# Sums of squares of heads 0 to 5 from three bfloat16 parts, in a new place of TensorE's order

## The chip, the cores and the metric

The kernel runs on one core of a Trainium2 chip. A core has a matrix engine (TensorE, PE in the profile; its weight loads are PEld), a vector engine (VectorE, DVE), an activation engine (ScalarE, ACT), a general engine (GpSimd, POOL) and a queue that issues transfers (SyncE, SP). Each engine works through its own list of instructions in order and waits on counters, called semaphores, that other engines raise. The working memory is SBUF, which all engines read and write; the results of TensorE land in PSUM, eight banks of 512 float32 per partition. The metric is the device time of one execution in microseconds (us), lower is better.

## The reference, cut to what matters

Sixteen images become 576 tokens of 256 numbers, which pass one layer of attention with eight heads and one layer of experts. The change lies in the attention:

```
Q, K, V = proj(Wq), proj(Wk), proj(Wv)            # 8 heads, 256 wide
A1 = Q1 . K1 * scaling ;  A2 = Q2 . K2 * scaling   # two halves of 128
attn = softmax(A1) - lam * softmax(A2)
O = attn @ V
rms = sqrt(mean(O * O, axis=-1) + EPS)             # per token and head
O = O / rms * rms_scale * (1 - LAMBDA_INIT)
out = concat(O) @ Wo.T
```

The mean of O * O needs, for every token and head, a sum over 256 squares, which lie on 128 partitions and in 2 chunks. A sum over partitions is done by TensorE, as a product with a column of ones.

## The kernel before, in words

The attention works in 16 units: a unit is one head and half of the tokens (288), so head `u // 2`. Scores are taken in groups of 108 tokens. All five engines follow an order that is written out by hand, in a function `step(s)` of each engine. In step s TensorE makes the projections of unit s+1 (four blocks of 128 rows, `project`), turns the attention weights of unit s-1 (`attn_transpose`), multiplies them with the tokens (`attend`), makes the scores of unit s+1 (`scores`), projects the output of an earlier head (`output_tile`, tiles 0, 1, 2 in odd steps and 3, 4 in even ones) and multiplies the attended tokens with the value weights (`values` of unit s-1). Nearly every product is three products of rounded halves (`mm3`, L418 to L420), since float32 operands are split into a rounded part ("hi", made by ACT) and the rest ("lo", made by DVE or POOL).

Steps 4 to 11 are a loop of two rounds of four steps; steps 0 to 3 stand before it, 12 to 14 and a tail behind it.

The sums of squares of a head are made in the odd step s for head (s-3)//2, that is for units s-3 and s-2, and run through four engines:

- ACT squares the two chunks of a unit's output (`sq`, L999) in the step after `values`.
- POOL adds the two chunks (`add_squares`, L1818), which gives `sqs`, 128 partitions by 288 tokens, float32.
- TensorE multiplies `sqs`, as the stationary operand, with a column of ones, one product for each of the five token tiles (`sum_squares`, L572). A float32 product is two records in the trace, each with its weight load: ten for one head. Before the change this stands between the transposes and the last projection of the step (`square_sums`).
- DVE scales the sums (`mean_squares`, L1353), POOL raises them to the power -1/2 (`rinv`, L1837), and DVE adds the output tiles times `rinv` to the tokens (`add_tile`, L1337).

Two banks tie this to TensorE again: tiles 0 and 2 of an output use bank 6, so tile 2 waits until tile 0 has been added; tiles 1 and 3 share bank 7 with the sums, so tile 1 waits for `mean_squares`.

In one step DVE's list is: subtract the row maximum (`subtract_max`, L1310; both inputs in SBUF), row sum (L1315), reciprocal, lambda scale, `ax_lo` (L1358, the rest of the attended tokens, from PSUM, which `values` waits for), additions and row maximum of the next scores (L1300, L1304), and `o_lo` (L1365, which the projections of a later step wait for, since they reuse the bank). POOL's list is: in even steps the rest of the next head's query and key weights (`qks`, 1024 wide, L1768), in odd steps the rest of the value weights and of the output weights (`vs`, `os`, 512 wide, L1768) and `rinv`; then in all steps the weighing of the attention (L1810, L1814) and `add_squares`.

## Time and profile before

| | |
|---|---|
| three runs | 318.57 us median, 318.38 to 320.24 |
| the profiled execution | 318.38 us |
| its span, first to last instruction | 316.6 us |
| TensorE busy | 301.1 us, 95% |
| VectorE busy | 224.0 us, 71% |
| ScalarE busy | 166.7 us, 53% |
| GpSimd busy | 152.5 us, 48% |
| mean granted TensorE clock | 0.998 |

The page gives each engine's busy time, then the span in 40 slices. The chain of waits follows the work that ended last back to the start and lists what it ran through. A timeline gives start, duration, engine, line, operation and tiles; "[0.56 <-ACT sq L999]" behind a row says that the engine stood idle for 0.56 us before it until that instruction of ACT ended. In these rows TensorE's instructions overlap, so what one of them costs is the distance to the next start, not its duration.

The attention steps 1 to 14 lie between about 42 and 178 us. A pair of an even and an odd step takes 19.8 us. Step 10 is at 128.97 to 137.92 us, step 11 at 137.92 to 148.82 us, and the trace repeats this pattern in the pairs before it.

### The profile page before, as it was taken

The numbers are of one execution on the slowest core, as the hardware profiler recorded it, in microseconds if no ns is written. First come the engines' busy times: TensorE is split into PE (matmuls) and PEld (weight loads), VectorE is DVE, ScalarE is ACT, GpSimd is POOL, SyncE is SP. The second block draws the span as 40 slices with busy tenths as digits, with TensorE's granted clock in tenths as the row PEclk, the third lists the DMA queues.
The fourth block names the chain that finished last, engine by engine and source line by source line (L and its number), as shares of the span: only waits on it lengthen the run. The fifth ranks groups of instructions, "written<-read, shape, count | busy, mean of one in ns | idle before, by whom it ended". The sixth has DMA issues, their size and how long they took to land.

```text
span 316.6 us, 6583 instructions
## 1 busy us (share of the span) xinstructions
PE 301.1 (95%) x2295; PEld 288.3 (91%) x2295; DVE 224.0 (71%) x530; ACT 166.7 (53%) x374; POOL 152.5 (48%) x167
## 2 busy tenths in 40 slices
PE   6998999999999999999999999999988999999983
PEld 6888989999999999999999999889977999999972
DVE  2987587677577675777788866788859888885325
ACT  3852647555665556655555532456535788663300
POOL 2372327756956569465663665418701432222313
PEclk9999999999999999999999999999999999999999
DMA  7931697070430704306045001003421222220052
GB/s 245 309 114 51 185 285 299 6 267 5 140 136 0 275 1 137 137 0 207 1 162 211 29 0 36 0 2 118 149 68 37 68 83 69 68 70 34 35 162 78
DMA packets 17816, 33.85 MB, mean 107 GB/s; under 512 B 2780, under 2 KB 11548, under 8 KB 16764
## 3 DMA queue, kind: packets, MB, share of 16 engines
q1 hardware_dynamic: 16572, 30.21, 29.3%
q0 software_dynamic: 1216, 3.28, 2.8%
q8 instruction: 16, 0.26, 0.3%
q14 instruction: 12, 0.10, 0.1%
HBM read 26.91 MB, written 6.57 MB: 106 GB/s over the span
## 4 chain that ended last, share of the span: by engine, by line
PE 77%; DVE 12%; DMA 4%; issue 2%; ACT 2%; POOL 1%; SPq 1%; POOLq 0%; DVEq 0%
PE ps L418 18%; PE ps L419 16%; PE ps L420 16%; PE ps L826 7%; PE ps L549 6%; PE ps L520 5%; PE ps L572 2%; PE ps L428 2%; PE ps L815 2%; DMA region<-in_x 2%; DMA ygot<-result_scratch 1%; PE ps L779 1%; PE ps L534 1%; DMA result_scratch<-yrow,slot 1%; DVE bns L1218 1%
## 5 line engine op out<-in xcount | busy, mean ns | idle before, releaser
L1894 POOL DMA_INDIRECT result_scratch<-yrow,slot x16 | 18.5, 1155 | 53.9 <-DVE yrow L1708 53.9
L931 ACT ACTIVATE oT<-ps,cst 128x288 fp32r<-128x288 f32 x32 | 16.0, 501 | 45.0 <-PE ps L420 45.0
L418 PE MATMUL ps<-hT,qks 128*128 128x288 f32 x128 | 39.3, 307 | 0.0
L419 PE MATMUL ps<-hT,qks 128*128 128x288 f32 x128 | 37.7, 295 | 0.0
L420 PE MATMUL ps<-hT,qks 128*128 128x288 f32 x128 | 37.7, 294 | 0.0
L931 ACT ACTIVATE qkT<-ps 128x288 f32<-128x288 f32 x64 | 25.9, 411 | 18.0 <-PE ps L420 18.0
L1818 POOL TENSOR_TENSOR sqs<-sq 128x288 f32<-128x288 f32 x16 | 13.0, 810 | 40.9 <-ACT sq L999 40.8
L1657 DVE TENSOR_TENSOR weu<-we,weu 128x704 fp32r<-128x704 f32 x32 | 27.3, 888 | 0.6
L1810 POOL TENSOR_TENSOR prob<-prob,rsum 108x648 f32<-108x648 f32 x15 | 19.0, 1268 | 13.1 <-DVE rsum L1325 12.9
L418 PE MATMUL ps<-weu,xcol 128*128 128x352 f32 x64 | 24.9, 389 | 0.4 <-DVE xcol L1684 0.3
L1337 DVE SCALAR_TENSOR_TENSOR hx<-ps,rinv,hx 128x256 f32<-128x256 f32 (+1 forms) x40 | 18.6, 477 | 9.2 <-PE ps L420 7.1
L418 PE MATMUL ps<-os,oT 128*128 128x256 f32 (+1 forms) x80 | 24.4, 305 | 0.0
L418 PEld LDWEIGHTS ps<-hT,qks 128*128 128x128 f32 x128 | 24.0, 188 | 0.2
L419 PEld LDWEIGHTS ps<-hT,qks 128*128 128x128 f32 x128 | 24.1, 188 | 0.0
L420 PEld LDWEIGHTS ps<-hT,qks 128*128 128x128 f32 x128 | 24.0, 188 | 0.0
L1365 DVE SCALAR_TENSOR_TENSOR oT<-ps,cst,oT 128x288 fp32r<-128x288 f32 x32 | 16.6, 517 | 10.5 <-ACT sq L999 10.4
L549 PE MATMUL ps<-aT,xg 108*128 108x108 f32 (+1 forms) x192 | 23.6, 273 | 0.0
L826 PE MATMUL ps<-we,ehT 128*128 128x256 f32 (+3 forms) x96 | 23.6, 381 | 0.0
L1768 POOL TENSOR_TENSOR qks<-qk_raw,qks 128x1024 fp32r<-128x1024 f32 (+1 forms) x8 | 21.5, 2685 | 3.9 <-ACT qks L931 3.9
L428 PE MATMUL ps<-ones 128*128 128x128 f32 x158 | 21.5, 290 | 1.6 <-DVE mv L1199 1.6
L549 PEld LDWEIGHTS ps<-aT,xg 108*128 108x128 f32 (+1 forms) x192 | 22.9, 191 | 0.1
L419 PE MATMUL ps<-os,oT 128*128 128x256 f32 (+1 forms) x80 | 22.4, 280 | 0.0
(203 smaller groups left out, 950.4 us busy)
## 6 DMA issues: line engine op xcount, KB each, us to landing
we<-in_wexp SPq DMA_DIRECT2D x8, 1088.0 KB, 5.6
qk_raw<-in_wqk SPq DMA_DIRECT2D x8, 512.0 KB, 7.6
slot_scratch<-zero SPq DMA_DIRECT2D x1, 2064.0 KB, 10.9
xrow<-slot_scratch SPq DMA_DIRECT2D x16, 129.0 KB, 2.0
v_raw<-in_wv SPq DMA_DIRECT2D x8, 256.0 KB, 2.8
o_raw<-in_wo SPq DMA_DIRECT2D x8, 256.0 KB, 3.0
region<-in_x SPq DMA_DIRECT2D x4, 384.0 KB, 5.7
r<-in_w SPq DMA_DIRECT2D x5, 256.0 KB, 2.8
```

The source lines that it names most:

```text
L418: nc.tensor.matmul(o, lhs[0], rhs[0], start=first, stop=False)
L419: nc.tensor.matmul(o, lhs[0], rhs[1], start=False, stop=False)
L420: return nc.tensor.matmul(o, lhs[1], rhs[0], start=False, stop=last)
L428: nc.tensor.matmul(ps[:, bank, 0:P], ones[:, :], ones[:, :], start=True, stop=True)
L549: l = nc.tensor.matmul(ps[:, k, GRP * g:GRP * g + n], xg[0:n, GRPS * (u % 2) + g, P * k:P * k + P], aT[0:n, GRP * g:GRP * g + n], start=Tr ...
L826: l = nc.tensor.matmul(ps[:, 6, 0:D], ehT[0:m, j % 2, c, :], we[0:m, part(e * EW + UPW + c * D, D)], start=c == 0, stop=c == HCH - 1)
L931: return nc.scalar.activation(o, i, ACT.Copy, scale=scale)
L1337: V.scalar_tensor_tensor(h[0:n, t, :], ps[0:n, bank, 0:D], rinv[0:n, t:t + 1], h[0:n, t, :], ALU.mult, ALU.add).then_inc(dve_f, 1)
L1657: V.tensor_tensor(weu[1][:, j % W_RING, n * half:n * half + n], we[:, part(e * EW + n * half, n)], weu[0][:, j % W_RING, n * half:n * half ...
L1768: return G.tensor_tensor(o, i, hi.bitcast(F32), ALU.subtract).then_inc(done, 1)
L1810: G.tensor_tensor(prob[:], prob[:], rsum[:, :].unsqueeze(2).broadcast_to([GRP, 2 * GRPS, GRP]), ALU.mult).then_inc(weighed, 1)
L1894: G.indirect_dma_start(ys_dram, bass.IndirectOffsetOnAxis(slot[:, j:j + 1], 0), yrow[:, j % 3, :], None, bounds_check=2 * TOK + SLOTS - 1) ...
```

## The change

For heads 0 to 5 the float32 sums are cut into three bfloat16 parts whose sum is exact. The first part is the upper half of the float32 word, read in place with a stride of two (`sq_top`). DVE makes the other two: `square_rest(u)` subtracts the upper half from the value (into `sqs1`), and then the upper half of that from it (into `sqs2`). Both are 128x288, float32, with both inputs in SBUF, and stand in DVE's list of steps 2 to 13 right behind `subtract_max` and ahead of the row sum. TensorE then makes 15 bfloat16 products for a head (three for each tile) with a bfloat16 column of ones, and waits for the second subtraction (`sq_parts`) where it waited for POOL's addition. These products move behind `attend` and ahead of `scores`. `mean_squares` moves, in DVE's list, from behind `subtract_max` to behind `ax_lo`. Heads 6 and 7 keep the float32 products.

```diff
-            sqs = sb("sqs", [P, 2, TOK], home=second)
+            sqs = [sb(f"sqs{i}", [P, 2, TOK], home=second) for i in range(3)]
...
+        sq_top = [a[:, :, :].bitcast(BF16).rearrange("p a (n w) -> p a n w", w=2)[:, :, :, 1] for a in sqs]
...
             def square_sums(hd, it):
-                pe.wait_ge(pool_sq, 2 * hd + 2 + 4 * it)
+                pe.wait_ge(sq_parts, 2 * hd + 2 + 4 * it)
                 if hd >= 1:
                     pe.wait_ge(dve_f, 5 * hd + 10 * it)
                 for t in range(TILES):
-                    l = sum_squares(hd, t, 7)
+                    for i in range(3):
+                        l = nc.tensor.matmul(ps[0:TROWS[t], 7, t:t + 1], sq_top[i][:, hd % 2, tcols(t)], onesb[:, 0:1],
+                                             start=i == 0, stop=i == 2)
                 l.then_inc(pe_stat, 1)
...
                     attn_transpose(s, it)
-                if s % 2 == 1 and s >= 3:
-                    square_sums((s - 3) // 2, it)
                 if s + 1 < UNITS:
                     project(s + 1, it, 3)
                 if 1 <= s <= UNITS:
                     attend(s - 1, it)
+                if s % 2 == 1 and s >= 3:
+                    square_sums((s - 3) // 2, it)
...
+            def square_rest(u, it):
+
+                p, c = (u // 2) % 2, slice(HALF * (u % 2), HALF * (u % 2) + HALF)
+                for i in range(2):
+                    if i == 0:
+                        dve.wait_ge(pool_sq, u + 1 + 4 * it)
+                    else:
+                        dve.wait_ge(sq_rest, u + 1 + 4 * it)
+                    V.tensor_tensor(sqs[i + 1][:, p, c], sqs[i][:, p, c], sq_top[i][:, p, c],
+                                    ALU.subtract).then_inc((sq_rest, sq_parts)[i], 1)
...
                 if 0 <= s < UNITS:
                     subtract_max(s, it)
-                if s % 2 == 1 and s >= 3:
-                    hd = (s - 3) // 2
-                    dve.wait_ge(pe_stat, hd + 1 + 2 * it)
-                    if hd >= 1:
-                        dve.wait_ge(pool_rinv, hd + 2 * it)
-                    mean_squares(P, slice(0, 4), 7)
-                    mean_squares(64, slice(4, 5), 7).then_inc(dve_stat, 1)
+                if 2 <= s < UNITS - 2:
+                    square_rest(s - 2, it)
...
                 if adding and s % 2 == 1:
+                    dve.wait_ge(pe_stat, hd + 1 + 2 * it)
+                    if hd >= 1:
+                        dve.wait_ge(pool_rinv, hd + 2 * it)
+                    mean_squares(P, slice(0, 4), 7)
+                    mean_squares(64, slice(4, 5), 7).then_inc(dve_stat, 1)
                     add_tiles(hd, it, tiles)
```

TensorE in an odd step of the loop, before: the last transpose of the attention weights, the sums (a float32 product is one row here), the first product of the last projection.

```order
L534 MATMUL ps<-ident,attn 108x72
L572 MATMUL ps<-ones,sqs 128x1 [waits dve_f,pool_sq]
L572 MATMUL ps<-ones,sqs 128x1 x3
L572 MATMUL ps<-ones,sqs 64x1
L418 MATMUL ps<-hT,qks 128x288 [waits dve_o]
```

The sums stand ahead of the last projection there, and wait for POOL. Now, from the end of the attended products (`ps<-aT,xg`) to the first of the scores:

```order
L553 MATMUL ps<-aT,xg 128x72
L585 MATMUL ps<-onesb,sqs 128x1 [waits dve_f,sq_parts]
L585 MATMUL ps<-onesb,sqs 128x1 x11
L585 MATMUL ps<-onesb,sqs 64x1 x3
L517 REGISTER_ALU
L519 REGISTER_ALU [waits act_q]
L524 MATMUL ps<-qkT 108x108 [waits dve_mask]
```

The five products became fifteen, wait for DVE instead of POOL, and stand behind the last projection and the attended products.

DVE in the same odd step, before, from the subtraction of the maximum to the lambda scale:

```order
L1310 TENSOR_TENSOR prob<-masked,smax 108x648 [waits attn_ready,dve_max]
L1376 REGISTER_ALU [waits pe_stat]
L1353 TENSOR_SCALAR ms<-ps 128x4 [waits pool_rinv]
L1353 TENSOR_SCALAR ms<-ps 64x1
L1315 TENSOR_REDUCE ssum<-prob 108x6 [waits act_exp]
L1319 RECIPROCAL rsum<-ssum 108x6 [waits dve_sum]
L1325 TENSOR_SCALAR rsum<-rsum,nlam 108x3 [waits dve_rec]
```

The scaling `ms`, which waits for TensorE's sums, stands ahead of the row sum there. Now, on to the scaling of the sums:

```order
L1320 TENSOR_TENSOR prob<-masked,smax 108x648 [waits attn_ready,dve_max]
L1368 TENSOR_TENSOR sqs<-sqs 128x288 [waits pool_sq]
L1368 TENSOR_TENSOR sqs<-sqs 128x288 [waits sq_rest]
L1325 TENSOR_REDUCE ssum<-prob 108x6 [waits act_exp]
L1329 RECIPROCAL rsum<-ssum 108x6 [waits dve_sum]
L1335 TENSOR_SCALAR rsum<-rsum,nlam 108x3 [waits dve_rec]
L1378 REGISTER_ALU
L1379 TENSOR_TENSOR axT<-ps,axT 128x288 [waits act_ax]
L1378 REGISTER_ALU
L1379 TENSOR_TENSOR axT<-ps,axT 128x288 [waits act_ax]
L1406 REGISTER_ALU [waits pe_stat]
L1374 TENSOR_SCALAR ms<-ps 128x4 [waits pool_rinv]
```

Two subtractions of `sqs` came ahead of the row sum, and the scaling `ms` went behind both halves of `ax_lo`. In even steps the two subtractions stand in the same place, ahead of the row sum. POOL's and ACT's lists are as before.

## Rows read from the trace of the kernel before

**Rows 1.** The page, part 4: the chain of waits, share of the span by engine.

```profile
PE 77%; DVE 12%; DMA 4%; issue 2%; ACT 2%; POOL 1%; SPq 1%; POOLq 0%; DVEq 0%
```

**Rows 2.** Timeline of PE, steps 10, 11: start, us, engine, line, op, out<-in, count.

```profile
136.33 0.29 PE L418 MATMUL ps<-axT,vs 128*128 128x288 f32 x1
...
140.29 0.41 PE L534 MATMUL ps<-ident,attn 108*108 108x108 f32 x3
140.55 1.20 PE L572 MATMUL ps<-ones,sqs 128*128 128x1 f32 x10
141.68 0.40 PE L418 MATMUL ps<-hT,qks 128*128 128x288 f32 x1
...
142.57 1.46 PE L549 MATMUL ps<-aT,xg 108*128 108x108 f32 x12
143.86 1.24 PE L520 MATMUL ps<-qkT 128*108 128x108 f32 x12
...
146.44 0.39 PE L418 MATMUL ps<-os,oT 128*128 128x256 f32 x1
```

**Rows 3.** Timeline of PE, the bfloat16 products of the routing and what follows.

```profile
209.57 0.18 PE L747 MATMUL ps<-both,trib 128*128 128x8 bf16 x1 [0.43 <-DVE both L1565]
...
210.41 0.40 PE L418 MATMUL ps<-h2T,w12s 128*128 128x288 f32 x1
```

**Rows 4.** Timeline of DVE, steps 10 and 11, idle time before a row in brackets.

```profile
130.44 1.11 DVE L1310 TENSOR_TENSOR prob<-masked,smax 108x648 f32<-108x648 f32 x1
132.93 0.83 DVE L1315 TENSOR_REDUCE ssum<-prob 108x6 f32<-108x648 f32 x1 [1.39 <-ACT prob L985]
...
134.28 0.81 DVE L1358 TENSOR_TENSOR axT<-ps,axT 128x288 fp32r<-128x288 f32 x2
...
138.16 0.52 DVE L1365 SCALAR_TENSOR_TENSOR oT<-ps,cst,oT 128x288 fp32r<-128x288 f32 x1 [0.56 <-ACT sq L999]
138.95 0.52 DVE L1365 SCALAR_TENSOR_TENSOR oT<-ps,cst,oT 128x288 fp32r<-128x288 f32 x1 [0.28 <-ACT sq L999]
139.39 1.11 DVE L1310 TENSOR_TENSOR prob<-masked,smax 108x648 f32<-108x648 f32 x1
141.78 0.22 DVE L1353 TENSOR_SCALAR ms<-ps 128x4 f32<-128x4 f32 x2 [1.29 <-PE ps L572]
141.93 0.81 DVE L1315 TENSOR_REDUCE ssum<-prob 108x6 f32<-108x648 f32 x1
```

**Rows 5.** Timeline of POOL, steps 10 and 11.

```profile
130.81 2.97 POOL L1768 TENSOR_TENSOR qks<-qk_raw,qks 128x1024 fp32r<-128x1024 f32 x1
...
139.76 1.86 POOL L1768 TENSOR_TENSOR vs<-v_raw,vs 128x512 fp32r<-128x512 f32 x1
141.58 1.28 POOL L1768 TENSOR_TENSOR os<-o_raw,os 128x512 fp32r<-128x512 f32 x1
142.83 1.17 POOL L1837 TENSOR_TENSOR rinv<-ms,mhalf 128x5 f32<-128x5 f32 x1
```

**Rows 6.** Timeline of DVE, steps 13 and 14.

```profile
162.36 0.82 DVE L1310 TENSOR_TENSOR prob<-masked,smax 108x648 f32<-108x648 f32 x1
...
170.91 0.70 DVE L1423 CAST w12s<-r 128x512 fp32r<-128x512 f32 x1
171.53 1.36 DVE L1310 TENSOR_TENSOR prob<-masked,smax 108x648 f32<-108x648 f32 x1
```

**Rows 7.** Timeline of POOL, step 14.

```profile
171.28 0.92 POOL L1768 TENSOR_TENSOR w12s<-r,w12s 128x256 fp32r<-128x256 f32 x1
```

**Rows 8.** Timeline of POOL, step 2.

```profile
52.43 2.97 POOL L1768 TENSOR_TENSOR qks<-qk_raw,qks 128x1024 fp32r<-128x1024 f32 x1
```

**Rows 9.** Timeline of DVE, step 2.

```profile
53.99 0.83 DVE L1315 TENSOR_REDUCE ssum<-prob 108x6 f32<-108x648 f32 x1 [0.81 <-ACT prob L985]
...
55.35 0.81 DVE L1358 TENSOR_TENSOR axT<-ps,axT 128x288 fp32r<-128x288 f32 x2
```

**Rows 10.** Timeline of PE: values of step 2, output tile 2 of step 13.

```profile
56.75 0.38 PE L418 MATMUL ps<-axT,vs 128*128 128x288 f32 x1
...
167.03 0.38 PE L418 MATMUL ps<-os,oT 128*128 128x256 f32 x1
```

More of the change, by code:

```diff
@@ L247, in build @@
         dve_o = sem("dve_o")
+        sq_rest = sem("sq_rest")
+        sq_parts = sem("sq_parts")
         pool_sq = sem("pool_sq")
@@ L570, in sum_squares @@
             def sum_squares(hd, t, bank):
-                return nc.tensor.matmul(ps[0:TROWS[t], bank, t:t + 1], sqs[:, hd % 2, tcols(t)], ones[:, 0:1],
+                return nc.tensor.matmul(ps[0:TROWS[t], bank, t:t + 1], sqs[0][:, hd % 2, tcols(t)], ones[:, 0:1],
                                         start=True, stop=True)
             def square_sums(hd, it):
-                pe.wait_ge(pool_sq, 2 * hd + 2 + 4 * it)
+                pe.wait_ge(sq_parts, 2 * hd + 2 + 4 * it)
                 if hd >= 1:
@@ L644, in _ @@
             keep_busy(8, 0)
-            square_sums(6, 0)
+            pe.wait_ge(pool_sq, 14)
+            pe.wait_ge(dve_f, 30)
+            for t in range(TILES):
+                l = sum_squares(6, t, 7)
+            l.then_inc(pe_stat, 1)
             attend(14, 0)
@@ L1817, in add_squares @@
                 pool.wait_ge(act_o, 2 * u + 2 + 8 * it)
-                G.tensor_tensor(sqs[:, (u // 2) % 2, HALF * (u % 2):HALF * (u % 2) + HALF], sq[:, 0, :], sq[:, 1, :],
+                G.tensor_tensor(sqs[0][:, (u // 2) % 2, HALF * (u % 2):HALF * (u % 2) + HALF], sq[:, 0, :], sq[:, 1, :],
                                 ALU.add).then_inc(pool_sq, 1)
```

## The prediction

> **What bounds the kernel now.** I read the chain of waits first. In it the reader is to see that TensorE holds 77% of the span and DVE 12% [rows 1]: nearly every microsecond that TensorE spends or waits in the attention is one of the kernel's. Then I read the timelines of TensorE, DVE and POOL side by side over one pair of steps, 10 and 11 [rows 2, 4, 5], because the change takes work from TensorE and gives it to DVE, in a stretch where POOL is at work as well. TensorE runs through without a gap there; DVE has gaps, among them 1.39 us ahead of the row sum of an even step and 1.29 us ahead of the scaling of the sums in an odd one [rows 4]. The question is whether the new subtractions fit into these gaps.
>
> **They meet POOL there.** The subtraction of the maximum is the nearest thing to the new instructions: a tensor_tensor of float32 with both inputs in SBUF. Alone, at 162.36, it takes 0.82 us [rows 6]. At 171.53 the same one takes 1.36: it was issued while POOL's w12s (171.28 to 172.20) was at work, and ended 0.69 after that one's end [rows 6, 7]. So such an instruction stands until POOL's is over and then needs 0.69 us for 648 elements. The row of 171.53 shows more: it stood directly behind DVE's cast, which ended at 171.61, and POOL's instruction, issued in the middle of the cast, still came first. It takes some 0.65 us alone (half of the 1.28 for 512 elements, [rows 5]), so it began about when the cast ended. Who waits gets the port, ahead of the next instruction of the engine that held it. A reduction is not held up: the row sum at 141.93 takes its 0.81 us inside POOL's os (141.58 to 142.86) [rows 4, 5].
>
> The Trainium skill (SBUF — State Buffer, Who interferes with whom) says the same of tensor_tensor with two SBUF inputs: it contends with a GpSimd instruction that reads SBUF, and the second to issue blocks until the first has finished. It does not say who comes first when both wait; by its sentence that issue order decides, POOL's instruction, issued earlier, would go ahead of the new one, which speaks against this change and against the first rival below.
>
> **Price of one subtraction.** 288 of 648 elements are 0.31 us behind a POOL instruction, and 0.13 more (0.82 less 0.69) where nothing blocks: 0.44. That its second input has a stride of two and 16 bits is not seen in any row; below it could be no cheaper than 0.31, and twice as dear at worst, if the elements came at half the rate. I take 0.31 and 0.44, since the output and first input are as in the row.
>
> **The even step.** The subtraction of the maximum ends at 131.55; POOL's qks, issued at 130.81, is at work until 133.78 [rows 4, 5]. The first new subtraction ends at 133.78 + 0.31 = 134.09, the second, which waits for it, at 134.53. The row sum began at 132.93: 1.6 us later. `ax_lo` moves from 134.28 to 135.9, its first half is there at 136.3, and TensorE's values begin at 136.33 [rows 2]: just in time, 0 to 0.1 lost. Ahead of the two `o_lo` there were 0.56 and 0.28 us of idle time [rows 4], so the first is about 1.0 late (139.7 instead of 138.68 at its end) and the second, with the next subtraction of the maximum behind it, about 0.7 (140.1 instead of 139.39).
>
> **The odd step.** The third projection of the step reuses the bank of the first `o_lo`. It begins some 0.8 ahead of the transposes, at about 139.5 [rows 2], so TensorE waits 0.2. POOL's vs is issued at 139.76, now ahead of the subtraction of the maximum, and takes 1.28 as the equal os does alone [rows 5], to 141.04; the subtraction ends at 141.73. The os, waiting since 141.0, goes next, to about 142.9; then the first new subtraction, to 143.2, and the second, to 143.6. The row sum, before at 141.93 [rows 4], is 1.65 late.
>
> TensorE saves the old sums: 1.13 us from 140.55 to 141.68 [rows 2]. The last projection now starts at 140.75 and the attended products at 141.64 (0.89 later, as between 141.68 and 142.57); they last 1.29 (142.57 to 143.86) and end at 142.93. The new sums must wait for the second subtraction, with 0.07 for the signal until 143.67: 0.74 us lost. What 15 bfloat16 products cost is not in the trace with a strided operand. The nearest row is the routing, 20 products of 8 columns in 0.84 us, 0.042 each [rows 3]: 0.63 us. The other end is the pitch of the float32 records, 1.13 / 10 = 0.113 each: 1.7 us. I take 0.63, as the type is the routing's. The scores then start at 144.3 instead of 143.86.
>
> The Trainium skill (TensorE: Matmul & The Clock Gate, Weight-path perf modes) lets fast weight load work on 128 weights of a type other than float32, with a step between columns that may be far larger than two. By that rule the stride costs nothing and the 0.63 stands; no run here shows it yet.
>
> The delay goes on to output tile 2, which waits for the addition of tile 0, and that for `rinv`. From the row sum at 143.6 it is 1.35 to `ax_lo` (as 132.93 to 134.28), 0.81 for its two halves, 0.22 for the scaling, 0.08 for a signal, 1.17 for `rinv` [rows 4, 5], about 0.5 for the addition (a like instruction, `o_lo`, takes 0.52) and 0.07 for a signal: 147.8, less some 0.2, since neighbours on DVE overlap by 0.08 (138.95 + 0.52 against 139.39). TensorE was there at 146.44 [rows 2] and would now be at 146.88. It starts at 147.55: 1.1 us later than before for the pair. In terms of TensorE: -1.13 + 0.63 + 0.2 + 0.74 + 0.7. DVE's addition has moved as far as TensorE, so the next even step starts as this one did, and the delay repeats. Note that the scaling behind `ax_lo` and the wait for the sums on DVE have gone with it; what is late in their place is the port.
>
> **The ends.** In step 2 the first subtraction waits until 55.40 [rows 8], the second ends at 56.15, the row sum comes 2.15 later than at 53.99 and `ax_lo` at 57.5 instead of 55.35 [rows 9]. There are no output tiles yet that would cover it: the values start at 58.0 instead of 56.75 [rows 10]: 1.2 us. Step 3 (head 0) starts without the delay of DVE, since TensorE has waited with it: no 0.2, the subtraction of the maximum is not late, but the two rests still wait for vs and os, 0.25 us less late than above: 0.8. Steps 4 to 11 are four pairs: 4.4. In step 13 splits of other weights stand on DVE between `o_lo` and the subtraction of the maximum at 162.36 [rows 6]. It comes about 0.5 later; both rests follow it with no POOL instruction in their way (0.9), and the row sum at about 164.55 plus the 3.95 from above is 168.5 for tile 2, instead of 167.03 [rows 10]: 1.4. Nothing behind it has slack on TensorE that would give it back: the stretch after it runs through to a block of filler products, which are as long as before.
>
> **Sum.** 1.2 + 0.8 + 4.4 + 1.4 = 7.8 us, on the profiled execution's 318.38: 326.2. The median of the runs is 318.57, 0.2 above the profiled one, so about **326 us**.
>
> **The rivals.**
>
> *The port does not stand in the way.* Place: the moment at which DVE's subtraction of the maximum ends and POOL's vs, os or qks waits. If DVE keeps the port for the next instruction, or needs no port for a 16-bit second input, the rests are over long before TensorE reaches the sums at 142.73 in step 11. Then a head saves 1.13 - 0.63 = 0.5, for five heads 2.5; step 13 loses still, since there the rests stand between the subtraction of the maximum (end 163.18) and everything else: row sum about 164.0, tile 2 at 167.95, 0.9 lost. Together -1.6: 316.8. It decides at whether the rests end before 142.73. For it: all the gaps on DVE. Against it: the row of 171.53, where DVE's next instruction did not keep the port. Chance 0.13.
>
> *Only the odd steps lose.* If the lateness of an even step does not carry over (POOL's qks done earlier, or more idle time ahead of `o_lo`), step 2 costs nothing and each of steps 3 to 11 costs 0.8 as step 3 does: 5 x 0.8 + 1.2 = 5.2: 323.6. Against it: qks fills POOL until 133.78 in each even step. Chance 0.13.
>
> *Strided weights load at the float32 pitch.* The sums take 1.7 us, 1.07 more; the scores of step 11 start at 145.4, tile 2 at 148.0, so a pair loses 1.5, step 3 1.3 and step 13 1.9: 1.2 + 1.3 + 6.0 + 1.9 = 10.4: 328.8. Chance 0.08.
>
> My forecast has 0.63, with 323.5 to 328 for its own range (0.25 us per head either way, and the price of a strided subtraction); 0.03 is left for what I do not see. The range of 322 to 329.5 takes in the forecast, the second and third rival, 0.8 of the chance. What counts as no change is 1%, 3.2 us, about what a measurement can tell here. Slower by more than that: 0.63, 0.08, 0.12 of the second rival, 0.83. The first rival lies within 1%: with the rest 0.14. Faster by over 1% would need all of the first rival's gain and none of its loss in step 13: 0.03.
>
> **What the profile after would show.** Right: in even steps the first rest takes over 2 us and ends just behind qks; in odd steps it ends behind os; TensorE stands 0.5 to 0.9 us ahead of the new sums and again ahead of output tile 2; the pair of steps 10 and 11 takes 20.9 us instead of 19.85; 15 sums take about 0.65. Wrong: rests of 0.4 us that follow the subtraction of the maximum at once, or POOL's vs and qks drawn out in their place; then the port goes to DVE, and the first rival holds. A pitch of 0.1 us in the sums would speak for the third.

## The result and the profile after

The median after is 321.38 us (320.34 to 322.30, 6 runs) against 318.90 (318.38 to 320.24, 6 runs): a ratio of 1.006, 95% interval 1.0031 to 1.009 (the two medians by themselves give 1.008). The change makes the kernel 0.6% slower: the forecast had the sign, its 7.8 us are three times the 2.5 between the medians, and 321.38 lies below its range. The profiled execution took 322.17 us with a span of 320.4, 3.8 more than before; 1.0 of that stands ahead of step 2, where the loads of the input landed later (median 6.8 us against 5.7), and some 0.5 is given back behind step 14. The chain of waits on the page, as [rows 1]:

```profile
PE 46%; DVE 29%; DMA 6%; issue 6%; POOL 5%; ACT 4%; SPq 2%; DVEq 0%; POOLq 0%; ACTq 0%
```

DVE's share has gone from 12% to 29%: much of what ends last now stands on DVE.

The steps' lengths, from the first projection behind the values of a step to that of the next, by the timeline of TensorE:

| | step 2 | step 3 | steps 4 to 11 | step 13 | the four together |
|---|---|---|---|---|---|
| before, us | 8.52 | 10.99 | 79.41 | 11.73 | 110.65 |
| after, us | 9.87 | 10.72 | 79.69 | 13.66 | 113.94 |
| difference | +1.35 | -0.27 | +0.28 | +1.93 | +3.29 |
| forecast | +1.2 | +0.8 | +4.4 | +1.4 | +7.8 |

The whole miss is in steps 3 to 11: +5.2 forecast, +0.01 measured. The timeline of TensorE after, with the values of step 2, an odd step of the loop (step 11, as [rows 2]) and step 13; idle time ahead of a row in brackets:

```profile
59.11 0.37 PE L422 MATMUL ps<-axT,vs 128*128 128x288 f32 x1 [0.86 <-DVE axT L1379]
...
142.68 0.41 PE L538 MATMUL ps<-ident,attn 108*108 108x108 f32 x3
142.90 0.38 PE L422 MATMUL ps<-hT,qks 128*128 128x288 f32 x1
...
143.77 1.50 PE L553 MATMUL ps<-aT,xg 108*128 108x108 f32 x12
145.11 0.63 PE L585 MATMUL ps<-onesb,sqs 128*128 128x1 bf16 x15
145.67 1.29 PE L524 MATMUL ps<-qkT 128*108 128x108 f32 x12
...
148.79 0.38 PE L422 MATMUL ps<-os,oT 128*128 128x256 f32 x1 [0.40 <-DVE hx L1347]
...
166.50 0.64 PE L585 MATMUL ps<-onesb,sqs 128*128 128x1 bf16 x15 [1.50 <-DVE sqs L1368]
```

In step 11 the 15 products take 0.56 us (145.11 to 145.67) where the ten records took 1.13, and nothing is waited for ahead of them. What is saved there goes again at output tile 2, which stands 0.67 behind the product before it (148.12), where it stood 0.16 behind before the change (146.28 to 146.44). In step 2 TensorE waits 0.86 for `ax_lo`, in step 13 1.50 for the second subtraction. The waits of TensorE over steps 2 to 13 (total, times, longest):

```profile
PE ps L422 <- DVE hx L1347: 1.9, 5, 0.4
PE ps L585 <- DVE sqs L1368: 1.5, 1, 1.5
PE ps L422 <- DVE axT L1379: 0.9, 1, 0.9
PE ps L422 <- DVE oT L1386: 0.2, 1, 0.2
```

All four name DVE; before there was one wait of 0.5, for ACT. DVE in steps 10 and 11 (as [rows 4]), and POOL (as [rows 5]):

```profile
132.76 1.11 DVE L1320 TENSOR_TENSOR prob<-masked,smax 108x648 f32<-108x648 f32 x1
133.80 0.44 DVE L1368 TENSOR_TENSOR sqs<-sqs 128x288 f32<-128x288 f32 x1
134.28 2.51 DVE L1368 TENSOR_TENSOR sqs<-sqs 128x288 f32<-128x288 f32 x1
136.71 0.81 DVE L1325 TENSOR_REDUCE ssum<-prob 108x6 f32<-108x648 f32 x1
...
142.08 0.81 DVE L1320 TENSOR_TENSOR prob<-masked,smax 108x648 f32<-108x648 f32 x1
142.82 0.44 DVE L1368 TENSOR_TENSOR sqs<-sqs 128x288 f32<-128x288 f32 x1
143.30 1.42 DVE L1368 TENSOR_TENSOR sqs<-sqs 128x288 f32<-128x288 f32 x1
144.64 0.81 DVE L1325 TENSOR_REDUCE ssum<-prob 108x6 f32<-108x648 f32 x1
...
146.59 0.21 DVE L1374 TENSOR_SCALAR ms<-ps 128x4 f32<-128x4 f32 x2
148.25 0.88 DVE L1347 SCALAR_TENSOR_TENSOR hx<-ps,rinv,hx 128x256 f32<-128x256 f32 x2 [1.46 <-POOL rinv L1858]
```

```profile
133.14 3.34 POOL L1789 TENSOR_TENSOR qks<-qk_raw,qks 128x1024 fp32r<-128x1024 f32 x1
...
142.10 2.30 POOL L1789 TENSOR_TENSOR vs<-v_raw,vs 128x512 fp32r<-128x512 f32 x1
144.37 1.49 POOL L1789 TENSOR_TENSOR os<-o_raw,os 128x512 fp32r<-128x512 f32 x1
...
146.96 1.18 POOL L1858 TENSOR_TENSOR rinv<-ms,mhalf 128x5 f32<-128x5 f32 x1 [1.10 <-DVE ms L1374]
```

The reader is to see who goes first. POOL's qks was issued at 133.14, inside the subtraction of the maximum; yet the first rest follows that at once, at its own 0.44 us, and qks ends 2.24 after the first rest's end, as long as it needs without company ([rows 4, 5]: 131.55 to 133.78). Only the second rest, which waits for a signal from the first, finds POOL ahead: 2.51 us. The odd step is the same with vs, 1.42. So it is in all 11 steps from 2 to 12. In step 13 no POOL instruction waits (os ends at 164.56, the subtraction of the maximum starts at 164.77), and the two rests take 0.93 together. In step 11 both rests are over at 144.72, 0.39 ahead of TensorE's arrival at the sums.

At TensorE's weight load the two groups over all six heads (ns, min/median/max):

```profile
L585 PEld LDWEIGHTS ps<-onesb,sqs x90: 96/97/147, 65.4 to 166.9; 128*128 128x128 bf16 x72, 128*64 128x64 bf16 x18
L585 PE MATMUL ps<-onesb,sqs x90: 163/163/193, 65.5 to 167.0; 128*128 128x1 bf16 x72, 128*64 128x1 bf16 x18
```

### The profile page after: what moved, and what is told of

Same layout as the page of the kernel before. It is cut to its first block, busy times and chain, and to the rows that moved or that the text cites. A ratio compares the mean times of both kernels' runs of the same rounds, so it can differ in the third digit from the quotient of the medians.

```text
span 320.4 us, 6669 instructions
## 1 busy us (share of the span) xinstructions
PE 302.1 (94%) x2325; PEld 288.7 (90%) x2325; DVE 246.1 (77%) x554; ACT 166.5 (52%) x374; POOL 158.1 (49%) x167
## 4 chain that ended last, share of the span: by engine, by line
PE 46%; DVE 29%; DMA 6%; issue 6%; POOL 5%; ACT 4%; SPq 2%; DVEq 0%; POOLq 0%; ACTq 0%
PE ps L422 11%; PE ps L423 9%; PE ps L424 9%; DVE sqs L1368 8%; PE ps L836 7%; DMA qk_raw<-in_wqk 4%; DVE prob L1320 3%; DVE hx L1347 2%; DVE ssum L1325 2%; PE ps L432 2%; DMA region<-in_x 2%; POOL rinv L1858 2%; DVE axT L1379 2%; PE ps L825 2%; ACT sq L1009 1%
## 5 line engine op out<-in xcount | busy, mean ns | idle before, releaser
L1368 DVE TENSOR_TENSOR sqs<-sqs 128x288 f32<-128x288 f32 x24 | 28.0, 1167 | 0.4
L1789 POOL TENSOR_TENSOR qks<-qk_raw,qks 128x1024 fp32r<-128x1024 f32 (+1 forms) x8 | 23.7, 2962 | 3.9 <-ACT qks L941 3.9
L432 PE MATMUL ps<-ones 128*128 128x128 f32 x158 | 22.4, 299 | 1.6 <-DVE mv L1209 1.6
```

The costliest lines, as they stand in the source:

```text
L432: nc.tensor.matmul(ps[:, bank, 0:P], ones[:, :], ones[:, :], start=True, stop=True)
L1368: V.tensor_tensor(sqs[i + 1][:, p, c], sqs[i][:, p, c], sq_top[i][:, p, c], ALU.subtract).then_inc((sq_rest, sq_parts)[i], 1)
L1789: return G.tensor_tensor(o, i, hi.bitcast(F32), ALU.subtract).then_inc(done, 1)
```

## The experiments

Each is an edit of the changed kernel; ratios are to the kernel before, run beside it (its medians were 318.62 in the first group of four kernels and 318.36 in the second, 318.06 to 318.89 beside the single runs). The edits are shown shortened: statements are drawn onto one line, `...` stands for what is left out, and a `#` comment says where a line goes.

**Who goes first, and does it matter?** `gap_reduce` puts a small reduction between the subtraction of the maximum and the first rest, so that the two no longer touch:

```
+ V.tensor_reduce(spot[:], smax[:], AX_X, ALU.max)    # step(), ahead of square_rest(s - 2, it)
```

> The change with one small reduction of DVE (108x6 to 108x1, some 0.2 us, it needs no shared port) between the subtraction of the maximum and the first of the two new subtractions in steps 2 to 13. Theory A: the forecast failed in one step alone, the order at the port; DVE's next instruction went first because it stood directly behind one that held the port. With a reduction between them POOL's waiting qks or vs goes first: the first subtraction takes over 2 us in even steps and ends behind qks, in odd steps about 1.5, TensorE stands 0.5 us or more ahead of the sums, and the time is near the forecast, 324 to 327 us. Rival B: other terms of the forecast are off as well (the slack of DVE is larger than was reckoned): the first subtraction is late, but the time stays within 1.5 us of the change, 320 to 323 us.

Measured: 322.44 us, ratio 1.0132 (1.0102 to 1.0163): the range of rival B, not of theory A. DVE in step 10:

```profile
133.63 1.11 DVE L1321 TENSOR_TENSOR prob<-masked,smax 108x648 f32<-108x648 f32 x1
134.67 0.15 DVE L1395 TENSOR_REDUCE spot<-smax 108x1 f32<-108x6 f32 x1
134.74 2.56 DVE L1369 TENSOR_TENSOR sqs<-sqs 128x288 f32<-128x288 f32 x1
```

In all even steps POOL now goes first: the first rest takes 2.56. The two rests together take 3.05 against 2.99, so the order in an even step is worth next to nothing. In the odd steps of the loop the first rest still takes 0.44. Step 3 is the exception: there both rests were held (1.47 and 1.41), and it took 11.82, 0.83 more than before: the 0.8 that the forecast had for it. In `gap_cast`, below, with 0.21 us more on DVE and the first rest not held, step 3 took 10.87. DVE in steps 3 and 11, the subtraction of the maximum and both rests (one row):

```profile
61.43 1.11 DVE L1321 TENSOR_TENSOR prob<-masked,smax 108x648 f32<-108x648 f32 x1
62.54 2.91 DVE L1369 TENSOR_TENSOR sqs<-sqs 128x288 f32<-128x288 f32 x2
...
143.09 0.81 DVE L1321 TENSOR_TENSOR prob<-masked,smax 108x648 f32<-108x648 f32 x1
143.90 1.91 DVE L1369 TENSOR_TENSOR sqs<-sqs 128x288 f32<-128x288 f32 x2
```

What tells the steps apart is not even and odd. POOL took the gap in the seven steps in which the subtraction of the maximum had itself been held by POOL's `add_squares` (2, 3, 4, 6, 8, 10, 12: 0.92 to 1.11 us; in step 10 `add_squares` ends at 134.06 and the subtraction 0.68 later), and left it in the four in which it had not (5, 7, 9, 11: 0.81 to 0.82).

`gap_cast` has a copy there:

```
+ V.tensor_copy(spot[:], ones[:])    # 128 x 128 float32, in the same place
```

> The change with a cast-like copy of DVE (128x128 float32, SBUF to SBUF, some 0.2 us) in the same place. Theory A1: any DVE instruction that uses the port keeps it for the next one behind it; the copy and the first subtraction both go ahead of POOL, the first subtraction takes 0.45 us, time as the change plus at most 0.5 us. Theory A2: the copy gives the port up at its end, as the cast at 171 us did before the change; POOL goes between the copy and the first subtraction, which takes over 2 us in even steps, and the time is near that with the reduction, 324 to 327 us.

Measured: 322.7 us, ratio 1.0147 (1.011 to 1.0184). The copy (0.21) and the first rest (0.44) both go ahead of POOL in all steps from 2 to 12. A pair of steps takes 20.2 us against 19.9 in the change: the 0.2 us a step on DVE reach the end, since tile 2 waits for DVE anyway (1.9 us over five steps in the change, 2.6 here). The order is as in the change; the time is more than was expected of it.

`gap_long` makes the gap 0.47 us long:

```
+ V.tensor_reduce(spot[:], masked[:, 0:GRPS, :], AX_X, ALU.max)    # 108 x 324
```

> The change with a longer reduction of DVE (108x324 to 108x3, some 0.45 us, no shared port) ahead of the first subtraction. In the run with the short reduction POOL went first in all even steps and, of the odd ones, in step 3 alone, and that step took 11.82 us against 10.99 before the change, 0.83 more, as the forecast had for it (0.8). Theory A: a gap this long lets POOL's vs go first in all odd steps too; then both subtractions of an odd step take about 1.45 us each, TensorE waits 0.5 to 0.9 us ahead of the sums, odd steps take 11.7 to 12.1 us, and the time is the forecast's, 325 to 328 us. Rival B: DVE's subtractions find room between vs and os all the same, odd steps stay at 10.9 to 11.1, and the time stays under 324.

Measured: 325.73 us, ratio 1.0223 (1.0191 to 1.0256): the forecast's time, but not by its mechanism. In even steps POOL goes first, in the odd ones of the loop the first rest still takes 0.44, though POOL's vs had been issued 1.1 us before and DVE's reduction stood between. The odd steps lengthen from 10.9 to 11.3, by 0.4 of the reduction's 0.47. The split is that of `gap_reduce`: in step 3 the subtraction of the maximum takes 1.11, both rests are held (2.59 together), and the step takes 11.79.

**Does the loss come back where POOL does go first?** `sub_halves` adds no work; it makes the subtraction of the maximum two instructions:

```
- V.tensor_tensor(prob[:], masked[:], smax..., ALU.subtract).then_inc(dve_sub, 1)
+ for g in (slice(0, GRPS), slice(GRPS, 2 * GRPS)):
+     l = V.tensor_tensor(prob[:, g, :], masked[:, g, :], smax[:, g]..., ALU.subtract)
+ l.then_inc(dve_sub, 1)
```

> The change, with the subtraction of the maximum in two instructions of 108 x 324 elements (0.44 us each by the rests' 0.44 of 288). POOL's qks or vs becomes ready while the first one stands. A, what stands ahead decides (behind a subtraction of the maximum DVE keeps the port): the second half takes 0.4 to 0.5 us and the first rest behind it 0.44. X, what comes next decides (the subtraction of the maximum gives way, a rest does not): the second half waits for POOL, 2.5 us in even steps and 1.4 in odd ones, and the time is that of the kernels with an instruction ahead of the subtraction, 330 us or more.

Measured: 333.91 us (one run; 318.12 beside it). DVE's two halves, in an odd and an even step, and POOL's instructions in the same steps:

```profile
128.39 0.77 DVE L1321 TENSOR_TENSOR prob<-masked,smax 108x324 f32<-108x324 f32 x1
129.09 1.57 DVE L1321 TENSOR_TENSOR prob<-masked,smax 108x324 f32<-108x324 f32 x1
...
140.40 0.78 DVE L1321 TENSOR_TENSOR prob<-masked,smax 108x324 f32<-108x324 f32 x1
141.10 2.66 DVE L1321 TENSOR_TENSOR prob<-masked,smax 108x324 f32<-108x324 f32 x1
```

```profile
128.77 1.53 POOL L1791 TENSOR_TENSOR vs<-v_raw,vs 128x512 fp32r<-128x512 f32 x1
...
140.78 2.63 POOL L1791 TENSOR_TENSOR qks<-qk_raw,qks 128x1024 fp32r<-128x1024 f32 x1
```

POOL comes in between the halves in even and odd steps, the exponentials behind them come later, and a pair takes 22.2 us: 2.3 more than in the change. So a lost port costs time in this kernel, for the subtraction of the maximum. What it costs for the rests, 1.1 a pair in the forecast, is seen only in step 3 of `gap_reduce` and `gap_long` (11.82 and 11.79 against 10.87 in `gap_cast`). The change did not pay that price, because the port was not lost where the forecast had it lost.

**What decides who goes first?** These are single runs, for their rows. First, the instruction ahead of the subtraction of the maximum, 128 x 128, of three kinds (`cast_first`, `copy_first`, `tt_first`):

```
+ V.tensor_copy(spot[:], ones[:])                           # step(), ahead of subtract_max(s, it);
+ V.tensor_tensor(spot[:], ones[:], ones[:], ALU.subtract)  # the third kernel has this one
```

> A cast of 128 x 128 elements (float32 to the routing's float32 form, result unused) stands directly ahead of the subtraction of the maximum in steps 2 to 13. In even steps POOL's qks becomes ready while the cast or what stands ahead of it is at work. T1, the kind of the instruction ahead decides, and behind a cast DVE does not keep the port: the subtraction of the maximum takes about 3 us in even steps (2.97 of qks, less what has passed, and 0.7 of its own) in place of 0.81 or 1.11. T2, the kind does not matter: it takes what it takes in the two kernels that follow, and 0.8 to 1.1 if none of the three differs.

> As the kernel with the cast, but the result is float32, so that the instruction is a copy without a change of type. T1: the subtraction of the maximum keeps the port (0.8 to 1.1 us in even steps), as a copy kept it between the subtraction of the maximum and the first rest. T2: the same time as behind the cast.

> As the two others, but with a subtraction of two float32 operands of 128 x 128 in SBUF (0.2 to 0.3 us) in place of the cast. T1: the subtraction of the maximum keeps the port, 0.8 us in even steps, and it is the added subtraction that may wait for POOL. T2: the same as behind the cast.

Measured: 334.71, 333.59 and 335.31 us. In all three the subtraction of the maximum takes 3.0 us in even steps and 1.9 in odd ones: POOL comes in, whatever the kind (in step 13, where none waits, it takes 0.8). T1, by which the kind decides, falls. Next, the waits of the subtraction (`tt_inside`: the added instruction between these waits and the subtraction) and the time for which POOL had waited (`tt_long`, 128 x 512 elements):

```
+ V.tensor_tensor(spot[:], ones..., ones..., ALU.subtract)  # behind wait_ge(attn_ready, ...); or 4 x as long
```

> As the kernel with the added 128 x 128 subtraction, but that one stands behind the two waits of the subtraction of the maximum, so that nothing is waited for between the two. W, the waits decide: DVE keeps the port for an instruction that has nothing to wait for, and the subtraction of the maximum takes 0.8 us in even and odd steps of the loop, with POOL's qks and vs drawn out instead. D, how long POOL has waited decides (0.2 us ahead of the end of the added one, as before): 3.0 us in even steps and 1.9 in odd ones, as in the kernel with the instruction ahead of the waits.

> As the kernel with the added 128 x 128 subtraction ahead of the waits, but with 128 x 512 elements (0.7 us by the 0.82 of 648), so that POOL will have waited some 0.6 us at its end instead of 0.2. W, the waits decide: the subtraction of the maximum takes 3.0 us in even steps and 1.9 in odd ones, as behind the short one. D, how long POOL has waited decides: it keeps the port and takes 0.8 us.

Measured: 337.31 and 346.66 us; the subtraction of the maximum again takes 3.0 and 1.9 in both. W (the waits decide) and D (the time that POOL has waited decides) fall. The second operand of the first rest (`rest_f32`), and an added subtraction behind that of the maximum (`gap_tt`):

```
- V.tensor_tensor(sqs[i + 1]..., sqs[i]..., sq_top[i]..., ALU.subtract)
+ V.tensor_tensor(sqs[i + 1]..., sqs[i]..., sqs[0]... if i == 0 else sq_top[i]..., ALU.subtract)
```

> The change, but the first rest subtracts the float32 words themselves instead of their upper halves (so the sums of squares of heads 0 to 5 lack their lower parts). N, the 16-bit second operand of the next instruction is what lets DVE keep the port: the first rest now waits for POOL, 2.5 us in even steps and 1.4 in odd ones, and the loop loses 0.5 to 1 us in a pair, some 2 to 4 us in all over the change. S, what stands ahead (the subtraction of the maximum) decides: the first rest still takes 0.44 us in all steps, and the time is that of the change.

> The change with a float32 subtraction of 128 x 128 elements (result unused) between the subtraction of the maximum and the first rest. N: the added one waits for POOL in every step, 2 us or more in even steps and over 1 us in odd ones. S: it takes 0.2 to 0.25 us behind the subtraction of the maximum, as the copy did in its place, and the first rest behind it 0.44 or, where a short instruction gives way, 1.4 to 2.5.

Measured: 321.5 and 323.18 us. With a float32 operand the first rest takes 0.44 as before; the added subtraction (0.28) and the rest behind it (0.45) both go ahead of POOL, which had waited from 132.93 on. N falls: the 16-bit type is not it. Last, a rest behind the short instruction (`spot_rest`; `sub_halves` above is the other of this pair), and a longer instruction ahead (`tt_longer`, 128 x 768):

```
+ V.tensor_tensor(spot[:], ones[:], ones[:], ALU.subtract)   # spot_rest: this, square_rest, then subtract_max
+ V.tensor_tensor(spot[:], ones[:]... [P, 6, P], ones[:]..., ALU.subtract)   # tt_longer: ahead of subtract_max
```

> The change, with both rests moved ahead of the subtraction of the maximum, and a float32 subtraction of 128 x 128 (result unused) ahead of them. A: the first rest stands behind the short instruction as the subtraction of the maximum did, and waits for POOL (2.5 us in even steps, 1.4 in odd ones). X: the first rest takes 0.44 us with POOL waiting, and the second one or the subtraction of the maximum waits. The time is beyond that of the change under both, as the subtraction of the maximum comes at least 1 us later in each step.

> As the kernel with the added subtraction of 128 x 512 elements ahead of the subtraction of the maximum, but 128 x 768 (result in bfloat16, unused): some 0.27 us longer, so that POOL has waited some 0.85 us when it ends, against 0.59 there. D, in a second form (from somewhere between 0.59 and 0.73 us of waiting on, POOL no longer comes in between two instructions of DVE that follow each other): the subtraction of the maximum keeps the port, 0.8 us, and the first rest may too. If it still takes 3.0 us in even steps and 1.9 in odd ones, D falls in this form as well, and only the subtraction of the maximum as the one ahead is left.

Measured: 352.22 and 351.45 us. In the first, the first rest is held (2.63 in even steps, 1.54 in odd ones): X (what comes next decides) falls, since a rest gives way as well; and A (what stands ahead decides) falls in its plain form by `sub_halves`, where half of the subtraction of the maximum did not keep the port for the other half. In the second, DVE in step 10:

```profile
126.99 1.17 DVE L1394 TENSOR_TENSOR spot<-ones 128x768 bf16<-128x768 f32 x1
128.09 3.00 DVE L1321 TENSOR_TENSOR prob<-masked,smax 108x648 f32<-108x648 f32 x1
```

POOL's qks, issued at 127.30, had waited 0.86 us at 128.16 and still came in, longer than the 0.73 of the change's even steps, where DVE's next went first. D falls in its second form. What is left is a list, not a rule: behind the whole subtraction of the maximum (and behind its second half) a touching DVE instruction went ahead of POOL every time that POOL waited; behind a cast, copy or subtraction on constants that stood ahead of it, or behind its first half, POOL did. The same copy and the same subtraction on constants, put behind it in `gap_cast` and `gap_tt`, let the first rest go ahead. So the instruction directly ahead does not decide by itself.

**What costs in the change, then?** `ms_first` puts the scaling of the sums ahead of `ax_lo` again (behind the lambda scale):

```
+ if adding and s % 2 == 1:
+     dve.wait_ge(pe_stat, hd + 1 + 2 * it)
...
+     mean_squares(64, slice(4, 5), 7).then_inc(dve_stat, 1)
  if 1 <= s <= UNITS:
      ax_lo(s - 1, it)
  if adding and s % 2 == 1:
-     dve.wait_ge(pe_stat, hd + 1 + 2 * it)
...
-     mean_squares(64, slice(4, 5), 7).then_inc(dve_stat, 1)
      add_tiles(hd, it, tiles)
```

> The change with the scaling of the sums ahead of both halves of the attended tokens' rest on DVE, instead of behind them. Theory A: in odd steps of the loop TensorE stands 0.4 us ahead of output tile 2, since the chain from the scaling over rinv to the addition of tile 0 ends late; 0.7 us earlier it ends before TensorE gets there, the wait goes, a pair of steps takes 19.4 to 19.5 us instead of 19.9, five heads give 2 us: 319.0 to 319.8. Rival B: the attended tokens' rest, later by 0.2 us, holds up the values instead, or POOL's rinv is held by os; the time stays within 0.7 us of the change.

Measured: 318.99 us, ratio 1.0004 (0.9982 to 1.0026). The waits of TensorE over steps 2 to 13:

```profile
PE ps L585 <- DVE sqs L1368: 1.5, 1, 1.5
PE ps L422 <- DVE axT L1379: 0.6, 1, 0.6
```

The wait at tile 2 is gone, and a pair takes 19.42 us, 0.43 less than before the change and 0.50 less than in it. `moved_only` is the counterpart: the float32 sums in the new place, the scaling behind `ax_lo`, no rests:

```
- pe.wait_ge(sq_parts, 2 * hd + 2 + 4 * it)      # square_sums
+ pe.wait_ge(pool_sq, 2 * hd + 2 + 4 * it)
...
+ l = sum_squares(hd, t, 7)                      # in place of the three products of a tile
- if 2 <= s < UNITS - 2: square_rest(s - 2, it)
```

> The move alone: float32 sums as before the change, without DVE's subtractions, but behind the attended products, and the scaling behind the attended tokens' rest. Theory A: the sums keep their 1.1 us, TensorE has no wait ahead of them, steps 2 and 13 lose nothing; the chain over the scaling and rinv starts at most 0.3 us behind the sums' end, which comes 1.1 us closer to output tile 2, so that tile 2 waits 0.2 to 0.5 us more: odd steps 11.1 to 11.4 us against 10.9, and 319.5 to 321. Rival B: nothing waits for it, odd steps as before, 318 to 319.

Measured: 320.25 us, ratio 1.0055 (1.0034 to 1.0075). The time is that of theory A, its place is not: steps 2 to 11 lose 0.1 at most in each, step 13 0.96, with these waits:

```profile
PE ps L422 <- DVE hx L1345: 0.8, 1, 0.8
PE ps L524 <- ACT qkT L939: 0.7, 1, 0.7
```

So the wait at tile 2 in the loop needs both, the rests on DVE and the scaling behind `ax_lo`; in step 13 the move alone (sums and scaling later, no rests) costs 1.0. `head5_old` leaves head 5 (step 13) as it was before:

```
+ if s == 13: square_sums_f32(5)          # PE, at the old place; on DVE the scaling at its old place too
- if 2 <= s < UNITS - 2: square_rest
+ if 2 <= s < UNITS - 4: square_rest
```

> The change for heads 0 to 4 only; head 5 (step 13) as before the change: float32 sums ahead of the last projection, scaling ahead of the row sum, no subtractions in steps 12 and 13. Theory A: step 13 loses 1.9 us in the trace of the change (13.66 against 11.73), of which about half is TensorE at half clock behind a wait of 1.5 us for the second subtraction; without it step 13 takes 11.7 us, its wait is 0.5 us, the clock stays at 1.0 there, and the time falls by 1.5 to 2 us to 319.0 to 320.0, a ratio to the kernel before of 1.000 to 1.003. Rival B: the loss is made elsewhere (start, loop), and the time falls by under 0.7 us.

Measured: 319.38 us, ratio 1.0029 (1.0009 to 1.0049); step 13 takes 11.70. `even_late` moves the rests of even steps on DVE behind the additions, just ahead of `o_lo`:

```
- if 2 <= s < UNITS - 2: square_rest(s - 2, it)
+ if s % 2 == 1 and 2 <= s < UNITS - 2: square_rest(s - 2, it)
+ if s % 2 == 0 and 2 <= s < UNITS - 2: square_rest(s - 2, it)     # behind add_tiles, ahead of o_lo
```

> The change with the two subtractions of even steps moved down DVE's list, behind the additions and ahead of the last two (o_lo), where POOL is idle; odd steps as in the change. Theory A: step 2 loses 1.2 to 1.35 us in the change because the row sum stands behind the subtraction that waits for qks, and the values wait for it; moved, step 2 takes 8.5 to 8.7 us instead of 9.9, no subtraction of an even step takes over 0.5 us, and steps 4 to 12 do not change (their even ones were 8.96 to 9.00 before and after): time 319.5 to 320.5. Rival B: o_lo, now later, holds the third projection of the next step, odd steps get longer by 0.2 us or more, and the gain is lost.

Measured: 321.18 us, ratio 1.009 (1.0063 to 1.0117), not what was expected. Step 2 loses nothing (8.41), but step 3 takes 11.98, 1.0 more than before. In the change DVE issued the subtraction of the maximum 1.47 us into step 3, ahead of POOL's vs (1.84). Here, behind the rests of step 2, it comes 2.02 into the step, behind vs (1.88), and takes 1.83 us in place of 1.11. TensorE now waits there, ahead of the sums and ahead of tile 2:

```profile
64.62 0.64 PE L585 MATMUL ps<-onesb,sqs 128*128 128x1 bf16 x15 [0.55 <-DVE sqs L1368]
68.48 0.38 PE L422 MATMUL ps<-os,oT 128*128 128x256 f32 x1 [0.57 <-DVE hx L1347]
```

**The three repairs together** (`combined`: `ms_first`, `even_late` and `head5_old`, no other edit):

> Three edits together: the scaling of the sums ahead of the attended tokens' rest, the subtractions of even steps moved down, and head 5 as before the change. Theory A: the parts add up. Against the kernel before: step 2 the same, odd steps 3 to 11 shorter by 0.45 to 0.55 us each (five, 2.5 us), step 13 the same: 316.0 to 316.7, a ratio of 0.991 to 0.994. Rival B: TensorE finds another wait (rinv, o_lo, the scores' copies) once these are gone, and a head saves under 0.2 us: ratio 0.997 or more.

Measured: 316.86 us, ratio 0.995 (0.9933 to 0.9968), a little less than was expected: faster than both kernels. A pair takes 19.3; step 3 takes 11.38, 0.39 more than before, with vs ahead of the subtraction of the maximum as in `even_late`. What is left of TensorE's waits over steps 2 to 13 (the first is in step 3):

```profile
PE ps L592 <- DVE sqs L1377: 0.5, 1, 0.5
PE ps L524 <- ACT qkT L950: 0.5, 1, 0.5
```

## Why the prediction was wrong

**The step that failed** is this one: "Who waits gets the port, ahead of the next instruction of the engine that held it." It was read from one row, the subtraction of the maximum behind a cast [rows 6, 7], and that row is right: `cast_first` shows it again in all 11 steps in which POOL waits. But for the pair that the change makes, a rest behind the whole subtraction of the maximum, the change's trace shows the other order in all 11 such steps. I carried the order from one pair of instructions to another.

**What hung on it.** In an even step nothing: `gap_reduce` turned the order round and the two rests took 3.05 instead of 2.99. In an odd step the forecast had vs, the subtraction of the maximum, os, first rest, second rest, with the second rest ending 0.74 us behind TensorE's arrival at the sums. Measured: subtraction, first rest, vs, second rest, os. The subtraction is not late, the second rest has one POOL instruction ahead of it and not two, and it ends 0.39 us ahead of TensorE. The sums' wait of 0.74 and the third projection's of 0.2 (named in the waits once, 0.2 in all 12 steps) do not exist. That is 0.94 of the 1.14 of a pair. The sign came out right without the loop: the 3.3 us measured lie in step 2, by the mechanism forecast, and in step 13, where 1.0 of them is a fall of the clock that the forecast did not have. That it held although steps 3 to 11 gave nothing is in part luck.

**The terms that were right, or nearly.**
- The saving: 1.13 became 0.56, forecast 0.63. Each product costs 0.037 us; the 0.042 of the routing [rows 3] was near. The weights with a stride of two load in 97 ns, those of the routing in 92 to 96: the third rival is out. The rule cited from the Trainium skill (TensorE: Matmul & The Clock Gate, Weight-path perf modes) agrees with this trace as far as the time of a load goes.
- The price of a rest: 0.44 without company, as taken; held, it ends some 0.31 behind POOL's.
- The wait at tile 2: forecast 0.7 in a pair, measured 0.51 in pitch (0.67 against 0.16; 0.40 of it idle time). The pair of steps 10 and 11 comes to -0.57 for the sums, +0.51 at tile 2 and +0.10 in small shifts elsewhere, 0.05 of it between the attended products and the sums (1.34 against 1.29): +0.04. The note that "the scaling behind `ax_lo` and the wait for the sums on DVE have gone with it" named the move and gave it no price of its own: `ms_first` shows that it costs 0.50 us a pair (19.92 against 19.42).
- Step 2: +1.2 forecast, +1.35 measured, by the mechanism named, though only the second rest was held. `even_late` shows that moving the rests of step 2 down gains little by itself: the loss comes back in step 3.
- Step 3: +0.8 forecast, -0.27 measured; the same failed step; in `gap_reduce` and `gap_long`, where both rests were held, it came to +0.83 and +0.80.
- Step 13: +1.4 forecast, +1.93 measured. Nearly 1.0 is delay (`gap_reduce` 12.72, `even_late` 12.69 against 11.73, with the clock granted in full). It is less than the 1.4 forecast, and not at its place: the working went by tile 2, and the trace has its wait of 1.50 ahead of the sums. Of the delay 0.6 goes with the later scaling, since `ms_first`, whose clock did not fall either, takes 12.09. The rest of the 1.93, about 1.0, is the clock, below.

**The first rival** ("If DVE keeps the port for the next instruction ... a head saves 1.13 - 0.63 = 0.5"; 316.8) had the right condition for the order but left out the wait at tile 2, since it did not count the second rest (held in each of the 11 steps, as it waits for a signal) and the scaling behind `ax_lo` together. With that wait taken away, `ms_first` saves 0.43 a pair, near its 0.5. The result lies between it and the forecast, in the 1% that stood for no change (chance 0.14).

**The rule on the port.** In the changed kernel POOL's qks was issued at 133.14 and DVE's first rest at 133.80, and the rest went first. The Trainium skill (SBUF — State Buffer, Who interferes with whom) has the order of issue decide; by that POOL would have gone first, as it did in `sub_halves` (issued at 140.78, DVE's second half at 141.10). The trace agrees with the exclusive use that the page states, in every step read here, and not with its order in 11 of 11 first rests of the change. What makes the difference is open: the kind of the instruction ahead, its length, the waits and the operand type of the next, and the time for which POOL had waited were each changed, and none of them by itself tells the cases apart. One sign goes with part of them. Where POOL came in behind an added instruction or behind the first half, that instruction had itself been held by POOL: the cast of `cast_first` took 0.44 to 0.51 us in steps 2 to 12 and 0.21 in step 13. The cast of [rows 6], too, was issued while POOL's `add_squares` (170.52 to 171.34) was at work. The sign does not decide: in the change's even steps the subtraction of the maximum had been held (1.11), and the first rest still went first; in its step 13 a cast of 128 x 256 had not been held (0.28 us; 0.56 in `cast_first`), and vs still went ahead of the cast behind it (1.37). Whether the semaphore that the subtraction signals at its end plays a part (its first half signals none) wasn't tried by itself, but the cast of [rows 6], which signals one, speaks against it, and so do `gap_cast` and `gap_tt`, whose added instruction signals none.

## What to carry to other kernels

Who goes first at a shared port is no property of two engines that one row can settle: read it for the very pair of neighbours that a change makes, and if the trace has no such pair, keep both orders as cases of like weight. Count beside the new instructions what they push back in their engine's list: here the scaling of the sums, moved behind `ax_lo`, turned a saving of 0.43 us a pair into a loss of 0.07. And to split one DVE instruction in two, beside instructions of POOL, cost 2.3 us a pair: 333.91 us in one run, in place of 321.38.

## What the runs showed of the hardware beside that

**A free port that POOL did not take.** `gap_long`, step 11, DVE and then POOL:

```profile
144.48 0.81 DVE L1321 TENSOR_TENSOR prob<-masked,smax 108x648 f32<-108x648 f32 x1
145.22 0.47 DVE L1395 TENSOR_REDUCE spot<-masked 108x3 f32<-108x324 f32 x1
145.62 0.44 DVE L1369 TENSOR_TENSOR sqs<-sqs 128x288 f32<-128x288 f32 x1
```

```profile
144.49 2.71 POOL L1791 TENSOR_TENSOR vs<-v_raw,vs 128x512 fp32r<-128x512 f32 x1
```

The subtraction ended at 145.29, and the reduction held no instruction of POOL up in the even steps of the same kernel, where qks began at the subtraction's end (the subtraction ended at 136.14, qks 2.24 later). Yet vs waited on: it ends at 147.20, 1.14 behind the first rest, as long as it needs without company (`sub_halves`: from 129.16 to 130.30). That the port was free is read from the even steps and not seen; the steps in which POOL left it are those in which the subtraction of the maximum had not been held (0.81 to 0.82).

**TensorE's clock in step 13.** The windows of the change, with the granted clock as the seventh column behind the window (PEclk):

```profile
166.00:170.60 4.60, 4.10 (x34) 4.07 (x35) 2.48 (x8) 1.26 (x4) 1.97 (x2) 0.63 0.98 382
160.08:166.00 5.92, 4.92 (x41) 4.78 (x39) 5.85 (x11) 3.30 (x9) 3.56 (x4) 1.00 0.20 58
```

The clock was granted in full until 166.0, TensorE then ended a wait of 1.50 us (166.50), and from 166.0 to 170.6 the mean is 0.63, between the two levels of 1.2 and 2.4 GHz. It fell in the profiled executions of the change, of `gap_cast`, `gap_long`, `rest_f32` and `gap_tt` (step 13: 13.66, 13.56, 14.08, 13.61, 13.64; waits ahead of the sums of 1.50, 1.63, 1.89, 1.49, 1.70), and not in those of `gap_reduce`, `even_late` and `ms_first` (12.72, 12.69, 12.09; waits of 1.56, 1.49, 1.49). What tips it is open, and the length of the wait alone is not it; a delay that costs 1.0 us by itself cost 1.9 with the fall.
